# Stacked keys and queries with the two halves of a block side by side

### What does this kernel compute?

```python
q = proj(layernorm(x), Wq, bq)             # (32, 16, 100, 16)
k = proj(ctx, Wk, bk); v = proj(ctx, Wv, bv)   # (32, 16, 1444, 16)
scores = clip(einsum('bhsd,bhtd->bhst', q, k) / 4, -50, 50)
probs = softmax(where(attend, scores, -10000.0))
delta = layernorm(rs * ((probs @ v) @ Wo.T + bo)) * gamma + beta
x = x + tanh(g0) * delta
x = x + tanh(g1) * ffn(layernorm(x))       # quantised activations and weights
```

### Which lines change?

In both stacked tensors the axes for the half (`KT`) and for the group of 32 partitions (`NQ`) change places. A transfer writes, for one group, both halves: its destination was two runs per partition, `NQ` rows apart, and is now one region of two adjacent rows. With the full chunk width of 484 both source and destination are one run of 3,872 bytes per partition; for the last chunk, 476 of 484 columns, two runs of 1,904 bytes remain. For the queries the destination becomes one run of 1,600 bytes in place of two of 800. The number of transfers, their bytes, the sizes of the matmuls and the order of all instructions stay.

```diff
-        q_st = [sb(f"q_st{i}", [3 * QR, KT, NQ, PW], f32r) for i in range(2)]
+        q_st = [sb(f"q_st{i}", [3 * QR, NQ, KT, PW], f32r) for i in range(2)]
...
-        k_st = [sb(f"k_st{i}", [3 * QR, KT, NQ, CW], f32r) for i in range(NKS)]
+        k_st = [sb(f"k_st{i}", [3 * QR, NQ, KT, CW], f32r) for i in range(NKS)]
...
-                        sp.dma_start(k_st[st_slot(b, u)][QR * part:QR * (part + 1), :, j, 0:CL[u]].bitcast(f32),
+                        sp.dma_start(k_st[st_slot(b, u)][QR * part:QR * (part + 1), j, :, 0:CL[u]].bitcast(f32),
...
-                            q_st[b.par][QR * part:QR * (part + 1), :, j, :].bitcast(f32),
+                            q_st[b.par][QR * part:QR * (part + 1), j, :, :].bitcast(f32),
...
-                                     k_st[st_slot(b, n // TPC)][:, pr // NQ, pr % NQ, t0:t0 + TL[n]],
-                                     q_st[b.par][:, pr // NQ, pr % NQ, :], start=True, stop=True)
+                                     k_st[st_slot(b, n // TPC)][:, pr % NQ, pr // NQ, t0:t0 + TL[n]],
+                                     q_st[b.par][:, pr % NQ, pr // NQ, :], start=True, stop=True)
```

### What did one profiled run look like?

How to read it: one execution, slowest core, us unless ns; L and a number is a source line. 1 busy time by engine, 2 the same in 40 slices (tenths; PEclk the granted TensorE clock), 3 DMA queues, 4 the chain that set the end, 5 groups by cost and what they waited for, 6 DMA issues and landing times.

```text
span 1347.5 us, 48025 instructions
## 1 busy us (share of the span) xinstructions
PE 1303.3 (97%) x19984; PEld 1207.4 (90%) x19984; DVE 1114.3 (83%) x2248; ACT 964.8 (72%) x1617; POOL 443.3 (33%) x751
## 2 busy tenths in 40 slices
PE   5999999999999999999999999999999999999993
PEld 4988999999999999999999999999999999999982
DVE  5878888888888888888888888888888888888864
ACT  3776777677777777777777777767777777777761
POOL 3323333323334322333332334332333332333310
PEclk9999999999999999999999999999999999999985
DMA  8867677667777767777767767766767776767630
GB/s 227 195 154 169 162 187 169 161 166 171 164 185 174 166 164 168 173 169 178 168 164 174 173 157 187 173 162 164 174 154 191 172 166 165 173 165 177 148 74 9
DMA packets 142511, 222.15 MB, mean 165 GB/s; under 512 B 29194, under 2 KB 135630, under 8 KB 142286
## 3 DMA queue, kind: packets, MB, share of 16 engines
q1 hardware_dynamic: 128632, 198.78, 61.3%
q0 software_dynamic: 12288, 19.69, 6.7%
q10 hardware_dynamic: 1366, 0.53, 0.2%
HBM read 54.00 MB, written 3.28 MB: 43 GB/s over the span
## 4 chain that ended last, share of the span: by engine, by line
PE 89%; SPq 4%; DVE 3%; DMA 2%; issue 1%; ACT 1%; POOL 0%; DVEq 0%; POOLq 0%
PE sc L1239 22%; PE pvb L1259 20%; PE cb L1294 19%; PE cb L1280 18%; SPq L309 4%; PE mb L1351 3%; PE mb L1320 2%; PE mb L1329 2%; DMA k_st<-k_lo 2%; PE mb L1366 2%; PE mb L1358 1%; DMA c_in<-in_ctxT 0%; PE mb L1313 0%; DVE c_hi L754 0%; PE mb L1335 0%
## 5 line engine op out<-in xcount | busy, mean ns | idle before, releaser
L556 ACT ACTIVATE e_sb<-sc 121x800 f32<-121x800 f32 (+1 forms) x768 | 645.6, 847 | 147.9 <-PE sc L1239 135.3
L1239 PE MATMUL sc<-q_st,k_st 96*121 96x200 f32 (+1 forms) x3072 | 472.2, 276 | 7.1 <-issue 3.0
L1239 PEld LDWEIGHTS sc<-q_st,k_st 96*121 96x121 f32 (+1 forms) x3072 | 411.6, 185 | 34.6 <-issue 8.5
L793 DVE TENSOR_SCALAR e_sb<-e_sb,hi_b 121x1600 f32<-121x1600 f32 (+1 forms) x384 | 399.6, 1048 | 0.8 <-ACT e_sb L556 0.8
L1259 PE MATMUL pvb<-e_sb,v_sb 121*32 121x100 f32 x12288 | 287.6, 251 | 0.0
L1259 PEld LDWEIGHTS pvb<-e_sb,v_sb 121*32 121x32 f32 x12288 | 266.3, 110 | 22.2 <-issue 19.0
L1294 PE MATMUL cb<-wv_hi,c_hi 128*121 128x256 f32 (+1 forms) x768 | 222.1, 289 | 1.6 <-DVE k_lo L784 1.3
L784 DVE SCALAR_TENSOR_TENSOR k_lo<-cb,bk_c,k_hi 128x484 fp32r<-128x484 f32 (+1 forms) x192 | 134.5, 700 | 107.5 <-ACT k_hi L568 107.5
L1294 PE MATMUL cb<-wv_hi,c_lo 128*121 128x256 f32 (+1 forms) x768 | 216.1, 281 | 0.0
L1294 PE MATMUL cb<-wv_lo,c_hi 128*121 128x256 f32 (+1 forms) x768 | 216.0, 281 | 0.0
L470 POOL DMA_DIRECT2D q_st<-bd_hi x256 | 164.0, 644 | 123.7 <-DVE bd_lo L839 120.7
(11 more groups left out here) (160 smaller groups left out, 1508.5 us busy)
## 6 DMA issues: line engine op xcount, KB each, us to landing
k_st<-k_hi SPq DMA_DIRECT2D x512, 121.0 KB, 2.9
c_in<-in_ctxT SPq DMA_DIRECT2D x64, 484.0 KB, 4.0
k_st<-k_lo SPq DMA_DIRECT2D x256, 121.0 KB, 2.9
k_st<-k_hi SPq DMA_DIRECT2D x256, 119.0 KB, 3.5
c_in<-in_ctxT SPq DMA_DIRECT2D x32, 476.0 KB, 4.7
k_st<-k_lo SPq DMA_DIRECT2D x128, 119.0 KB, 3.2
q_st<-bd_hi POOLq DMA_DIRECT2D x256, 50.0 KB, 3.3
q_st<-bd_lo POOLq DMA_DIRECT2D x128, 50.0 KB, 3.3
```

What stands on the lines that cost most here:

```text
L556: nc.scalar.activation(e_sb[e_slot(b, n)][0:TL[n], k * SW:(k + 1) * SW].rearrange("p (o c) -> p o c", o=2), sc[q % NSC][0:TL[n], :, 0:2 * PW],
L793: V.tensor_scalar(e, e, E_LO, hi_b[b.par][0:TL[n], n:n + 1], ALU.max, ALU.min).then_inc(clip_done, 1)
L1239: last = T_.matmul(sc[q % NSC][0:TL[n], e // 2, (e % 2) * PW:(e % 2 + 1) * PW], k_st[st_slot(b, n // TPC)][:, pr // NQ, pr % NQ, t0:t0 + T ...
```

### What were the times without the change?

| What | Before |
| --- | --- |
| Median of 3 runs | 1345.64 us (1344.66 to 1347.27) |
| Span of the profiled execution | 1347.5 us |
| TensorE matmul busy | 1303.3 us (97%) |
| TensorE weight load busy | 1207.4 us (90%) |
| VectorE busy | 1114.3 us (83%) |
| ScalarE busy | 964.8 us (72%) |
| GpSimd busy | 443.3 us (33%) |
| Queue q1 (transfers sent by SyncE among them) | 128632 packets, 198.78 MB, 61.3% of 16 engines |
| Queue q0 (software) | 12288 packets, 19.69 MB, 6.7% |
| Matmul wait for the first scores of a chunk that ended with a `k_st` transfer, with the weight loads' | 5.3 us in 11 waits |

### What was predicted before the run?

The prediction took TensorE to bound the kernel from 200 to 1000 us. Gains of 0.5 us at the start and 1 to 2 us in steady waits, less some, made about 1.5 us off 1345.64: 1344.1 us, between 1340 and 1348.

### Faster or slower?

Change in run time: -0.26%.

| What | Before | After |
| --- | --- | --- |
| Median (runs) | 1345.73 us (14: 1342.28 to 1349.63) | 1341.95 us (14: 1340.44 to 1344.34) |
| Ratio of after to before, 95% interval | | 0.9974 [0.9964, 0.9984] |
| Span of the profiled execution | 1347.5 us | 1339.3 us |
| TensorE matmul busy | 1303.3 us | 1299.1 us |
| GpSimd busy | 443.3 us | 421.9 us |

What follows compares the result with a forecast made beforehand.

Steps and rivals of the forecast that it cites:

- TensorE bounds the middle: From 200 to 1000 us, matmuls busy 399.23 and 398.74 of 400 us; transfer changes could give about 2 us in 800.
- The DMA engines set no pace: From 200 to 1000 us, DMA engines are busy 0.72 of the time; packets fall, bytes and number of transfers stay.
- SyncE's issue of a key transfer stays near 598 ns: On SyncE, one issue should stay near 598 ns; a context load with four times the runs takes 586 ns.
- A transfer with half the packets lands a fifth sooner: At the start, a fifth off the 2.67 us landing after twelve issues would give 0.5 us.
- the 5.3 us ended by key transfers: Steady work's 11 waits ended by stacking transfers; landings 0.3 to 0.6 us earlier return 1 to 2 us, part becoming other waits.
- The runs hardly show in the issue: On SyncE, the number of runs hardly shows: four times a stacking transfer's runs take the queue 586 ns.
- The sum: Whole kernel: 0.5 plus 1 to 2 us, less some, about 1.5 us off 1345.64, giving 1344.1 us.
- The other side: Long runs land 1 us later, delaying a tenth to a third of 96 chunks: about 1349 us; slower by over 0.2%: 0.15.

### Why the prediction came near the time and missed the place

The measured outcome is a kernel 0.26% faster (1341.95 us in place of 1345.73, ratio 0.9974 [0.9964, 0.9984]). What makes it faster is that each transfer writes one run per partition in place of two: with the new order of axes but the runs split again by eight unused columns, the kernel took 1345.26 us beside 1345.08. Its main cause inside the kernel, as far as the traces show it: the stacked queries land earlier, and TensorE no longer waits for them at the start of batches 1 and 2. Those two waits were 1.55 and 1.46 us in the trace before and are absent after; the first two batches went from 77.58 to 73.64 us. A run that kept the old layout and only sent the queries' high parts as soon as they were written, and the low parts last, ended the same waits (73.98 us) and took 1341.77 us beside 1345.71, ratio 0.9964 [0.9950, 0.9978], so earlier queries are worth as much as the whole change gave. The timed halves do not say that the queries are the larger part: with their layout alone changed the kernel took 1343.72 us beside 1345.08, ratio 0.9991 [0.9980, 1.0002], and with the keys' alone 1344.08 beside 1345.08, ratio 0.9989 [0.9979, 0.9999].

Point by point:

- *TensorE bounds the middle, so little can be had there.* This held: from 200 to 600 us its matmuls were busy 399.23 us before and 399.46 after, out of 400.
- *The DMA engines set no pace, and packets fall while bytes stay.* Packets and bytes did as said: 24,576 packets fewer at 198.78 MB, and a share of 61.9% after 61.3%. That the engines set no pace fits the full middle.
- *SyncE's issue of a key transfer stays near 598 ns.* It held for the median, 597 ns after. The least fell from 585 to 507 ns.
- *A transfer with half the packets lands a fifth sooner.* This did not happen. The key transfers' median time to landing was 3.2 us before and 3.1 after, and 3.2 with twice the packets; that of the query transfers was 3.3, 3.4 and, with four runs, 3.5 us. For a transfer issued by GpSimd the Trainium skill, page "DMA: Bandwidth & Descriptors", section "Anatomy of one DMA — SWDGE (gpsimd) path", puts about 2 us down to fixed cost, mostly the confirmation of the last byte. By that rule the number of runs hardly matters to the landing of so small a transfer, and the traces of the query transfers agree.
- *The waits that the change can shorten are the 5.3 us ended by key transfers, of which 1 to 2 us come back.* This is the step that failed. It looked for waits under the keys' name only. The waits for the stacked queries stood elsewhere in the same views, as 3.0 us of "issue" in 2 waits before scores, because the profile ties no event to a landing of GpSimd's queue; after the change they were zero. And the 5.3 us were less than they seemed: they add the idle time of the matmuls (2.0 us) to that of the weight loads (3.3 us) for the same landings. After the change the sum was 4.7 us in 6 waits (from 11), and the matmuls' own part was 2.0 us as before: in these traces nothing came back there.
- *The runs hardly show in the issue.* The prediction read that from SyncE and said nothing of GpSimd, which issues the query transfers: 498 ns with one run, 533 with two, 551 with four. In batch 1, where its first two issues took 2.28 and 2.40 us before and 0.60 and 0.89 after, the chain of twelve shrank from 11.19 to 7.67 us. Only 0.4 of these 3.5 us are twelve times 35 ns; most of the rest is long issues that are gone. In the trace before, 66 of 67 query issues over 0.64 us end about 0.1 us after a `TENSOR_SCALAR` or `CAST` of VectorE that ran beside them, and the two of batch 1 sit beside an unbroken series of such instructions.
- *The sum: 1.5 us off, 1344.1 us.* It is 3.8 us by the medians, 2.2 to 4.8 by the interval. The time lies within the range of 1340 to 1348 us, which was wide enough to hold a wait that the sum lacked. The gain was over the 0.2% to which the prediction gave a chance of 0.29.
- *The other side: long runs land 1 us later for a tenth to a third of 96 chunks and make it 1349 us.* It did not come; the landings show nothing of it. The sum was wrong too: 10 to 32 chunks at 1 us each would give about 1355 to 1377 us.

That the number of runs is the lever, and not the addresses, is shown: in the new order with eight unused columns that split the runs again, the kernel took 1345.26 us beside 1345.08, ratio 1.0000 [0.9987, 1.0012]. With four runs per transfer it went the other way: 1350.41 us beside 1345.71 for the queries (1.0030 [1.0018, 1.0042]), 1346.86 for the keys (1.0016 [1.0005, 1.0027]).

How much of the first two batches' 3.9 us is scatter can be seen from the other traces. Over the same stretch the three kernels without the waits took 73.64 to 74.86 us. The four with two runs per query transfer and the old order of issue took 75.81 to 78.41, 1.6 of the 78.41 being a fall of TensorE's clock. The means are 2.8 us apart, or 2.4 without that fall.

What stays open. The two halves' shares are not settled: the sum of their gains, 0.20%, lies within the interval of the whole, but the queries' alone is not clear of zero, although its trace had lost both waits and 2.7 us in the first two batches. Through which wait the keys' half pays was not found; landing and median issue did not move, and the 29 batches of the middle (1160.93 to 1165.11 us with at most two runs per query transfer) do not separate the kernels. That the long issues come from VectorE's work beside them is read from the traces and was not tested. Sending the high parts first also frees GpSimd for its next work 4.1 us earlier; what that alone is worth was not tried. Of the 8.2 us between the two profiled executions, 2.4 lie after the last chunk's scores began (47.6 and 45.2 us, at a mean granted clock of 0.61 and 0.66) and 0.9 before the first (34.7 and 33.8); neither was tied to the change.

### What carries over to other kernels?

When a wait in the view is called "issue" and recurs at the same point of a loop, look at what that point waits for in the code, and at the landings of every queue it needs, GpSimd's too, before summing only the waits that carry a transfer's name. Merging two runs into one saves little on a single transfer, 35 ns here. Look for a chain of such issues that ends just where the busiest engine arrives. And where such a chain is late, starting it earlier may be worth as much as making it shorter: 0.36% here, with the layout left alone. In a chain that GpSimd issues, look also at what VectorE runs in the same microseconds.

### What did the runs show of the hardware that was not expected?

- GpSimd's issue of a small transfer rose with the runs it writes, 498, 533 and 551 ns for 1, 2 and 4 runs on each of 32 partitions, while SyncE's median was 597, 598 and 606 ns for 1, 2 and 4. SyncE's least fell from 585 to 507 ns with one run.
- GpSimd's first two query issues of batch 1 took about 2.28 and 2.40 us in every kernel that kept both the old issue order and two or four runs, and 0.60 and 0.89 us with one run; with the high parts first, 0.63 and 0.77. The long ones lie beside an unbroken series of VectorE's `TENSOR_SCALAR` and `CAST` instructions and end about 0.1 us after one of them. In the kernel before, 66 of 67 query issues over 0.64 us end so.
- TensorE's granted clock fell from the upper to the lower level right after waits of 1.64 and 2.48 us at batch 1, in two kernels, and did not after waits of 1.2 to 1.6 us at the same place in three others, nor in the three kernels without the wait. The fall of the first cost 1.6 us in four steps.
- Between places in SBUF a packet's time went with its bytes: 68 ns for 968 bytes, about 135 for 1,936 (estimated above) and 273 for 3,872. Doubling the key transfers' packets brought the queue's share of the engines to 62.6%, at 0.4% more bytes, where kernels with the packets of before had 61.1% to 62.1%.
